# Attention units ordered by query chunk, with earlier first-chunk projections, 48-row stack transfers and maxima rows read by ScalarE

**Profile.** One profiled execution on the slowest core, in us unless ns is written; L12 is line 12 of the kernel. 1 busy time (PEld: TensorE's weight loads), 2 busy tenths in 40 slices (PEclk: granted clock), 3 DMA queues, 4 the chain that ended last, 5 costly groups with the idle time before them and its releaser, 6 DMA issues.

```text
span 298.1 us, 4782 instructions
## 1 busy us (share of the span) xinstructions
PE 269.2 (90%) x1594; PEld 153.8 (52%) x1594; DVE 202.2 (68%) x670; ACT 138.0 (46%) x232; POOL 48.4 (16%) x45
## 2 busy tenths in 40 slices
PE   0899886989698969999999999999999999999996
PEld 0746544534363313344334433342457777778996
DVE  3019899876489997999989997986448365436111
ACT  1142553343135405658984698568753433435000
POOL 0961464476400000340000000000000000000000
PEclk9999999899799966999999999999999999999999
DMA  7920000004566415796010000000000000000111
GB/s 200 351 103 0 3 0 0 1 0 147 173 180 213 123 27 142 229 334 149 2 29 3 2 3 2 0 4 0 3 0 2 0 1 2 0 0 0 55 35 55
DMA packets 13585, 19.18 MB, mean 64 GB/s; under 512 B 2600, under 2 KB 10632, under 8 KB 13560
## 3 DMA queue, kind: packets, MB, share of 16 engines
q1 hardware_dynamic: 13560, 18.87, 21.2%
HBM read 14.37 MB, written 4.19 MB: 62 GB/s over the span
## 4 chain that ended last, share of the span: by engine, by line
PE 60%; DVE 16%; issue 8%; ACT 7%; DMA 5%; SPq 3%; POOL 0%; DVEq 0%; ACTq 0%; POOLq 0%
PE pair L758 11%; PE pv L705 9%; PE bank L674 9%; PE pair L688 8%; PE bank L804 8%; DMA region_a<-in_wo_t 3%; ACT region_a L928 3%; PE pair L552 3%; DVE junk L1148 3%; PE pair L694 2%; PE pv L758 2%; SPq L461 2%; PE pair L649 1%; DVE ss L1045 1%; PE pair L768 1%
## 5 line engine op out<-in xcount | busy, mean ns | idle before, releaser
L1148 DVE CUSTOM_DVE_ANT_0 junk<-bank,cst 128x512 bf16<-128x512 f32 (+1 forms) x192 | 95.8, 552 | 12.9 <-PE bank L674 12.4
L928 ACT ACTIVATE region_a<-pair 128x1024 f32<-128x1024 f32 (+3 forms) x96 | 74.0, 814 | 43.5 <-PE pair L694 28.9
L674 PE MATMUL bank<-k_stack,q_stack 96*128 96x512 bf16 (+1 forms) x192 | 53.9, 346 | 5.2 <-DMA k_stack<-spread 2.6
L688 PE MATMUL pair<-q_stack,k_stack 99*128 99x512 bf16 (+3 forms) x192 | 51.1, 335 | 1.0 <-ACT region_a L928 1.0
L705 PE MATMUL pv<-region_a,vals 128*32 128x512 f32 (+3 forms) x384 | 40.9, 498 | 0.1
L674 PEld LDWEIGHTS bank<-k_stack,q_stack 96*128 96x128 bf16 x192 | 17.1, 100 | 44.4 <-DVE mpart L1148 30.8
L688 PEld LDWEIGHTS pair<-q_stack,k_stack 99*128 99x128 bf16 x192 | 17.7, 99 | 17.1 <-ACT region_a L928 7.6
L694 PE MATMUL pair<-later_b,ident_b 128*128 128x128 bf16 x128 | 25.2, 219 | 0.0
L804 PE MATMUL bank<-w_down_hi,hidden 128*128 128x256 f32 x128 | 23.0, 282 | 0.0
L959 ACT ACTIVATE vals<-pair 128x512 f32<-128x512 f32 x16 | 9.6, 598 | 25.5 <-PE pair L768 25.4
L804 PEld LDWEIGHTS bank<-w_down_hi,hidden 128*128 128x128 f32 x128 | 19.8, 189 | 0.0
(11 more groups left out here) (134 smaller groups left out, 416.3 us busy)
## 6 DMA issues: line engine op xcount, KB each, us to landing
spread<-region_c SPq DMA_DIRECT2D x8, 384.0 KB, 2.9
q_stack<-spread SPq DMA_DIRECT2D x48, 64.0 KB, 2.2
k_stack<-spread SPq DMA_DIRECT2D x48, 64.0 KB, 2.3
x_t<-in_xt SPq DMA_DIRECT2D x2, 512.0 KB, 9.1
region_b<-in_x SPq DMA_DIRECT2D x2, 512.0 KB, 10.1
region_c<-in_win_t SPq DMA_DIRECT2D x1, 1024.0 KB, 4.9
region_c<-in_wup_t SPq DMA_DIRECT2D x1, 1024.0 KB, 7.0
region_c<-in_wdown_t SPq DMA_DIRECT2D x1, 1024.0 KB, 11.6
```

Source lines behind the costliest of these rows:

```text
L674: nc.tensor.matmul(bank[use % RING][:, 0:keys], q_stack[0:KROWS, g, i // QT, j, i % QT * P:(i % QT + 1) * P], k_stack[0:KROWS, g, k, j, 0: ...
L688: last = nc.tensor.matmul(pair[m % 2][:, e, 0:BANK - q0], k_stack[0:KROWS + MROWS, g, b // QT, j, b % QT * P:(b % QT + 1) * P], q_stack[0: ...
L928: nc.scalar.activation(probs[:, m % PRING, :, 0:columns], pair[m % 2][:, :, 0:columns], ACT.Exp, scale=HD ** -0.5).then_inc(exp_ready, 1)
L1148: nc.vector.tensor_tensor_reduce(junk[:, use % RING, 0:keys], bank[use % RING][:, 0:keys], cst[:, mask:mask + keys], 1.0, LOWEST, ALU.add, ...
```

**Timings so far.**

| | before |
|---|---|
| time, median of 3 runs | 298.88 us (298.65 to 299.45) |
| the profiled execution's own time / its span | 299.9 us / 298.1 us |
| TensorE busy | 269.2 us (90%) |
| VectorE busy | 202.2 us (68%) |
| ScalarE busy | 138.0 us (46%) |
| GpSimd busy | 48.4 us (16%) |
| mean granted clock of TensorE | 0.971 |
| chain of waits: TensorE / VectorE / DMA | 60% / 16% / 5% of the span |

**Reference program.**

```python
x = x + spectral(layernorm(x))        # q, kv -> fft per head, unit length, cumsum over tokens, product, ifft, @ W_o.T
h0 = layernorm(x)
a = rmsnorm(h0) * ln1_w
q, k, v = (a @ W.T for W in (Wq, Wk, Wv))           # 16 heads of 16
scores = where(causal, einsum("qd,kd->qk", q, k) / 4, lowest)      # per head
attn = einsum("qk,kd->qd", softmax(scores), v) @ Wo.T
mod = 0.1 * tanh(attn @ A)
h = rmsnorm(h0) * ln2_w
gate = silu(h @ W_in.T + mod * (h @ A) @ B)
x = x + h0 + (gate * (h @ W_up.T)) @ W_down.T
```

**Modification.** Units go by query chunk: the four groups of the first chunk, then the four of the second. The tile q_stack is laid out by chunk, and the MLP's high parts, which lie in the space of the stacks, move with it. The projections go by chunk as well; the four of the first chunk (before: two) stand inside the loop of the first stage, in iterations 8 to 11, on TensorE, ScalarE and VectorE. Stacks are loaded by unit in six transfers of 48, 32 and 16 rows (before: twelve of 16 rows), q's by reading one part several times. The rows of maxima are copied out of the bank by ScalarE (before: VectorE). The model of the order starts the ring at 500 ns (before: 8500 and 15500 for the first two units).

```diff
+UNITS = [(g, c) for c in range(NC) for g in range(NG)]
+STEPS = [(unit, b, q0) for unit, (_, chunk) in enumerate(UNITS) for c, b, q0 in attention_steps() if c == chunk]
...
-FIRST_STACKS, NEXT_STACKS = 8500, 15500
+FIRST_STACKS = 500
...
-    project = 2 * NC
+    project = 2 * NI
...
-PROJECTIONS = [(hf, c, w) for hf in range(NI) for c in range(NC) for w in range(2)]
+PROJECTIONS = [(hf, c, w) for c in range(NC) for hf in range(NI) for w in range(2)]
...
-STACK_LOADS = 2 * SLOTS
+STACK_LOADS = 2 * MROWS
...
-            def load_stacks(g, c, landed):
+            def load_stacks(unit):
+                g, c = UNITS[unit]
+                sp.wait_ge(parts_out[c][g * NI // NG], 32)
                 for w, stack in enumerate((q_stack, k_stack)):
-                    for slot, part0 in enumerate((Q_PART, K_PART)[w]):
-                        sp.dma_start(stack[slot * HD:(slot + 1) * HD, g, c, :, :].rearrange("p h n -> p (h n)"),
-                                     spread[w, part0, c, g]).then_inc(landed, 16)
+                    row = 0
+                    for copies in range(MROWS, 0, -1):
+
+                        if w == 0:
+                            src = spread[w, MROWS - copies, c, g].unsqueeze(1).broadcast_to([HD, copies, G * BANK])
+                        else:
+                            src = spread[w, 0:copies, c, g].rearrange("k d n -> d k n")
+                        place = stack[row:row + copies * HD, c, g, :, :] if w == 0 else stack[row:row + copies * HD, g, c, :, :]
+                        sp.dma_start(place.rearrange("p h n -> p (h n)"), src).then_inc(stacked[unit], 16)
+                        row += copies * HD
...
-                if n == 1:
-                    sp.wait_ge(parts_out[0], 16 * 2)
-                    load_stacks(0, 0, first_stacked)
-                if n == 2 * NC - 1:
-                    sp.wait_ge(parts_out[0], 16 * 2 * NC)
-                    load_stacks(0, 1, stacked[0])
+                if n in (1, 3):
+                    load_stacks(n - 1)
+                    load_stacks(n)
 
             for un in range(NU):
-                g, c = divmod(un, NC)
-                sp.wait_ge(ring_read, UNIT_READY[un])
-                sp.dma_start(q_stack[KROWS:KROWS + MROWS, g, c, :, :],
+                g, c = UNITS[un]
+                sp.wait_ge(mrows_ready, un + 1)
+                sp.dma_start(q_stack[KROWS:KROWS + MROWS, c, g, :, :],
                              mrows[:, un % 2, :]).then_inc(max_landed[un], 16)
-                if un < NG - 1:
-                    sp.wait_ge(parts_out[(un + 1) * NI // NG], 16 * 2 * NC)
-                    for half in range(NC):
-                        load_stacks(un + 1, half, stacked[un + 1])
+                if un < 2:
+                    for half in range(2):
+                        load_stacks(NG + 2 * un + half)
                 if un == 1:
...
-                if n == NT:
-                    project_part(0)
                 if 0 <= n - 2 < NT:
                     turn_prod(n - 2)
                 if 0 <= n - 1 < NT:
                     cumulate(n - 1)
-                if n == NT + 2:
-                    project_part(1)
-
-            for n in range(EARLY, 2 * NC):
-                project_part(n)
+                if 0 <= n - NT < 2 * NI:
+                    project_part(n - NT)
...
+            def read_rows(use):
+                u = USES[use][0]
+                act.wait_ge(pe_ring, use + 1)
+                if u >= 2:
+                    act.wait_ge(max_landed[u - 2], 16)
+                nc.scalar.copy(mrows[:, u % 2, :], bank[use % RING][0:MROWS * G, :]).then_inc(mrows_ready, 1)
...
+                if kind == RING_USE and USES[n][1] is None:
+                    read_rows(n)
...
-                if n == NT + 2:
-                    other_parts(0)
-
-            for n in range(1, 2 * NC):
-                other_parts(n)
+                if 0 <= n - NT < 2 * NI:
+                    other_parts(n - NT)
...
-                if n is None:
-                    dve.wait_ge(pe_ring, number + 1)
-                    if of >= 2:
-                        dve.wait_ge(max_landed[of - 2], 16)
-                    nc.vector.tensor_copy(mrows[:, of % 2, :], bank[number % RING][0:MROWS * G, :])\
-                        .then_inc(ring_read, 1)
-                else:
+                if n is not None:
                     maxima(number)
```

More of the change, by code:

```diff
@@ L91, in score_chunks, with diagonal, last_of_unit @@
             for j in range(G) for i in range(c * tiles, (c + 1) * tiles) for k in range(c + 1)]
-STEPS = attention_steps()
+UNITS = [(g, c) for c in range(NC) for g in range(NG)]
+STEPS = [(unit, b, q0) for unit, (_, chunk) in enumerate(UNITS) for c, b, q0 in attention_steps() if c == chunk]
 NSTEP = len(STEPS)
+UNIT_STEPS = [max(n for n, (unit, _, _) in enumerate(STEPS) if unit == un) + 1 for un in range(len(UNITS))]
+def diagonal(n):
+    unit, b, _ = STEPS[n]
+    return b * P >= UNITS[unit][1] * BANK
+def last_of_unit(n):
+    return n + 1 in UNIT_STEPS
 CHUNKS = [score_chunks(c) for c in range(NC)]
@@ L107, in ring_uses @@
     for u in range(NU):
-        for n in range(len(CHUNKS[u % NC])):
+        for n in range(len(CHUNKS[UNITS[u][1]])):
             uses.append((u, n))
@@ L115 @@
 USES = ring_uses()
+MAXIMA_DONE = [sum(n is not None for _, n in USES[:use + 1]) for use in range(len(USES))]
 UNIT_READY = [USES.index((u, None)) + 1 for u in range(NU)]
 RING_USE, PAIR, WEIGH, PROJECT, VALUES = "ring use", "pair", "weigh", "project", "values"
-FIRST_STACKS, NEXT_STACKS = 8500, 15500
+FIRST_STACKS = 500
 def attention_order():
     handoff, dma = 100, 2500
-    stacks = {0: FIRST_STACKS, 1: NEXT_STACKS}
+    stacks = {0: FIRST_STACKS}
     pe = act = 0.0
@@ L137, in attention_order @@
     use = m = step = tile = 0
-    project = 2 * NC
+    project = 2 * NI
     never = float("inf")
-    while step < NG * NSTEP:
+    while step < NSTEP:
         at_use = at_pair = at_weigh = at_project = at_values = never
@@ L148, in attention_order @@
             at_values = parts_done if tile == 1 else 0
-        elif m < 2 * NG * NSTEP:
-            g, n = divmod(m // 2, NSTEP)
+        elif m < 2 * NSTEP:
             if m < PRING or (m - PRING) // 2 in weighed:
-                at_pair = max(landed.get(g * NC + STEPS[n][0], never), exp_done.get(m - 2, 0))
+                at_pair = max(landed.get(STEPS[m // 2][0], never), exp_done.get(m - 2, 0))
         if 2 * step + 1 in exp_done:
-            at_weigh = max(exp_done[2 * step + 1], pv_free if STEPS[step % NSTEP][1] == 0 else 0)
+            at_weigh = max(exp_done[2 * step + 1], pv_free if STEPS[step][1] == 0 else 0)
         start, _, kind = min((max(pe, at), rank, kind) for rank, (at, kind) in enumerate((
@@ L164, in attention_order @@
                 u, n = USES[use]
-                keys = CHUNKS[u % NC][n][3]
+                keys = CHUNKS[UNITS[u][1]][n][3]
                 pe = start + keys * 0.42
                 dve = max(dve, pe + handoff) + 70 + keys * 1.04
-                if n == len(CHUNKS[u % NC]) - 1:
+                if n == len(CHUNKS[UNITS[u][1]]) - 1:
                     dve += 500
@@ L185, in attention_order @@
             order.append((kind, m))
-            c, b, q0 = STEPS[m // 2 % NSTEP]
-            pe = start + 2 * (BANK - q0) * 0.42 + (110 if b * P >= c * BANK else 0)
+            _, _, q0 = STEPS[m // 2]
+            pe = start + 2 * (BANK - q0) * 0.42 + (110 if diagonal(m // 2) else 0)
             buffer_free = weighed[(m - PRING) // 2] if m >= PRING else 0
@@ L193, in attention_order @@
             order.append((kind, step))
-            c, b, q0 = STEPS[step % NSTEP]
+            _, _, q0 = STEPS[step]
             pe = start + (BANK - q0) * 1.83
             weighed[step] = pe
-            if b == (c + 1) * BANK // P - 1:
+            if last_of_unit(step):
                 act = max(act, pe + handoff) + 480
@@ L210, in split_turns @@
 def split_turns():
-    return {ORDER.index((PAIR, 2 * NSTEP * (1 + p // 4) + 4 + 3 * (p % 4))): p for p in range(SPLITS)}
+    return {ORDER.index((PAIR, 2 * UNIT_STEPS[len(UNITS) - 4 + p // 4] + 4 + 3 * (p % 4))): p for p in range(SPLITS)}
 HIGH_TURNS = split_turns()
-PROJECTIONS = [(hf, c, w) for hf in range(NI) for c in range(NC) for w in range(2)]
-FIRST_TURN = NG * NSTEP - 7
-EARLY = 2
-STACK_LOADS = 2 * SLOTS
+PROJECTIONS = [(hf, c, w) for c in range(NC) for hf in range(NI) for w in range(2)]
+FIRST_TURN = NSTEP - 7
+STACK_LOADS = 2 * MROWS
 class Counted:
@@ L335, in seq_preln_kernel @@
         rest = sb("rest", [P, 2, BANK])
-        q_base, q_stack = next_base(), sb("q_stack", [P, NG, NC, G, BANK], BF16)
+        q_base, q_stack = next_base(), sb("q_stack", [P, NC, NG, G, BANK], BF16)
         k_base, k_stack = next_base(), sb("k_stack", [P, NG, NC, G, BANK], BF16)
@@ L375, in seq_preln_kernel @@
         w_in_hi = placed("w_in_hi", [P, NI, F], q_base)
-        w_up_hi = placed("w_up_hi", [P, NI, F], k_base)
```

(137 more changed lines are left out.)

**Estimate beforehand.** TensorE sets the pace from about 120 us, so only its earlier losses can be won: 5.4 + 4.1 + 2.6, less 1.5, is 10.6 us, most of it expected. Forecast 289 us, between 284 and 296 us.

**After the run.** The edit cost 6.3% of the run time.

The changed kernel took 317.54 us (median of 4 runs, 316.78 to 318.95) against 299.16 us before: a ratio of 1.0629, with a 95% interval of 1.0583 to 1.0674. It is 18.4 us slower. The profiled execution took 316.89 us, with a span of 315.1 us and a mean granted clock of 0.946. TensorE is busy as long as before (269.9 us), so the loss is idle time. Where single executions of a kernel were over 1.5% slower than its fastest one, the ratio leaves them out; this concerns only the kernel with the rows ahead of bulk (four of its ten executions, 302.4 to 304.46 us).

A forecast was written before the change was run, and what follows sets the result against it.

The forecast's parts named there:

- the idle time that it counted as won: TensorE before 120 us: 5.4 us idle in two stretches, plus 2.6 us of smaller gaps; slow clock another 4.1 us.
- strongest way to the other side: Third unit's maxima rows queue behind 3 MB of MLP weights, TensorE stalls; with a worse first stage, about 301 us.
- The ring should start some 6 us sooner: Before the first score: stack issue per unit falls from 6.5 to about 3.2 us and parts come earlier.
- Two more projections' parts ... lengthen the first stage by an estimated 1.5 us: First stage: two more projections' parts on VectorE cost an estimated 1.5 us, taken off the gain.
- The gap at 104 us should close: TensorE, 104 to 112 us, busy 5.20 of 8 us: small units first make pairs available sooner.
- The 2.6 us of smaller gaps: TensorE's smaller gaps, counted in the sum of time to win at 2.6 us.
- TensorE's total work: Over the whole kernel, the total of TensorE's work does not change; only its idle time and slow clock can be won.
- the early idle time: TensorE at 72 to 80 us, busy 5.36 of 8 us, idle 2.64 us just before the first score at 79.17 us.
- VectorE's eight copies: VectorE loses eight copies of 0.68 us, which it needs to keep up.

The follow-up runs named there:

- the kernel with the rows ahead of bulk: Changed kernel with ring start at 9000 ns, MLP weights after the fourth unit's rows, and SyncE sending needed maxima rows before stacks and stores: 300.26 us, ratio 1.0002.

**Why the prediction was wrong.**

The prediction was 289 us, faster by 10 us. The measured time is 317.54 us, 18.4 us slower than before. Two steps failed: a stall that the prediction named was given too little weight, and it cost 11.4 us; and the idle time that it counted as won was not won, so that even without that stall the kernel took 306.15 us, 7.0 us more than before.

**The main cause.** A small urgent send stood behind large ones that nobody was waiting for. The kernel issues all its transfers from SyncE, one after another. Attention goes by units, and TensorE can make a unit's final scores, its pairs, only when the unit's rows of maxima have landed in the stack of q. After the change the third unit's rows (12 KB) leave right behind 3 MB of MLP weights, at 118.54 us, and TensorE can go on at 127.95 us, just after the weights have landed (127.6 us); it stands 8.1 us, and then works at half clock (granted clock 0.50 from 124 to 132 us). With the weights alone issued two units later, that wait went and the kernel took 306.15 us: 11.4 of the 18.4 us. Before the change the sends were in the same order, but the unit ahead was a large one (32 score chunks, of the second 512 queries) whose pairs kept TensorE busy until the rows had landed. Putting the small units (16 chunks) together took that cover away: the last pair ahead starts 10.0 us before the third unit's first, against 0.4 us before the change. The prediction named this very mechanism as its strongest way to the other side, at about 301 us, which is 12 us above its forecast and holds a worse first stage too, and gave a slower outcome a chance of 0.09. So the stall's price was not far off, and the step that failed is the weighing: the 11.6 us of the weights' landing had been read from the trace, as had the shortness of the small units, and they were not set against each other.

**"The ring should start some 6 us sooner".** The first score came at 80.81 us, 1.6 us later than before (79.17 us). This step took the issue of a unit's stacks to be halved and their parts to come earlier. The halved number of transfers did shorten their issue: three take 1.8 to 1.9 us, so a unit's six take 3.7 us against 6.5 us (3.2 us was forecast). But the parts were not earlier: the first store of parts left at 70.73 us, against 66.81 us before. GpSimd had its third part of the first projection behind its own last tile of the first stage, and made it at 69.48 us though the second part was done at 60.0 us. With that moved forward alone the first score came at 76.05 us, 3.1 us before that of the kernel before, half of the 6 us forecast, and the time fell by 3.6 us to 313.98 us. The projections were moved earlier on three engines, but not on the fourth.

**"Two more projections' parts ... lengthen the first stage by an estimated 1.5 us".** The last tile of the first stage's output was copied at 68.55 us against 64.61 us before: 3.9 us, mis-sized by 2.4 us. How much of this is VectorE's was not separated.

**Idle time that moves.** In the changed kernel TensorE stands 8.9 us before the first score, with projections behind that could run. With them put ahead the wait fell to 1.2 us and the time stayed (318.12 us): TensorE stood 4.8 us for the rows of the first unit instead. With the weights moved as well the time was 305.78 us, against 306.15 us with the weights moved alone: again nothing, and 6.7 us of waiting for those rows, which SyncE issued 5.4 us after they were ready, behind stacks and stores. Only with the rows put ahead of that bulk too did the time fall, to 1.0002 of the kernel before (0.9962 to 1.0043; 300.26 us as the median of all ten executions). So the loss is gone once nothing large stands ahead of the rows of maxima: 11.4 us by the weights, and some 6 us by stacks and stores together with the order of TensorE's program. Whether the sends alone would have done for these 6 us, without that order, was not tried.

**"The gap at 104 us should close".** There TensorE has used up the pairs of a small unit while VectorE still takes the 32 chunks of maxima of the first large one. The gap moved to where the first large unit now stands, and VectorE is still the longer of the two. Before, TensorE was busy 5.20 and 7.84 us in the two stretches of 8 us from 104 us, at clocks of 0.64 and 0.72: 3.0 us idle and 4.1 us given away by the clock, 7.0 in all. With the weights later, it was busy 5.90 and 8.00 us in the two from 140 us, at 0.62 and 0.74: 2.1 and 4.3 us, 6.4 in all. In the best kernel, with the weights later, the rows ahead of stacks and stores and GpSimd's third parts sooner, the three from 124 us hold 2.4 and 4.3 us, 6.7 in all (7.21, 6.44 and 8.00 us busy, at 0.95, 0.50 and 0.91). The prediction counted nearly 7 us as won here, of the 12.1 us that it added up before it took off 1.5. That they stayed is about as much as the best kernel, at 296.15 us, falls short of 289. The 2.6 us of smaller gaps in the sum stand on no row shown, and no run tells whether they were won.

**What held.** TensorE's total work did not change (269.9 against 269.2 us), and the early idle time could be won: in that best kernel TensorE is busy 7.36 and 7.90 of 8 us in 68 to 84 us at full clock, against 8.00 and 5.36 us before, at a clock of 0.79 in the second stretch. VectorE's eight copies did go to ScalarE at 0.57 us each; no run tried that alone, so its part is open, as is that of the 48-row transfers.

**What to carry to other kernels.**

When work is reordered, go through the list of sends too: for each small transfer that an engine will wait for, add up the bytes ahead of it in its queue and set their landing time against the work that the waiting engine has left at that point. Moving a step earlier on some engines brings nothing if one engine in its chain still has it at the old place of its program. And an idle stretch is only won if what follows was waiting for it: with a wait of 8.9 us brought down to 1.2 us the kernel took 318.12 us, against 317.54 us with it.

**What the runs showed of the hardware.**

SyncE's issue is a cost of its own: in the changed kernel a transfer of a stack took about 0.6 us of its time whether it held 64 or 192 KB (three in 1.80 us), and in the kernel before one of 64 KB took 0.45 us (six in 2.73 us), so that half the number of transfers did not take half the time. With the ring and the weights both later, the stacks and stores ahead of it held back a ready 12 KB row by 5.4 us with no weights in the queue.

TensorE's granted clock was at its lower level, 0.50, in the stretches that hold the end of its two longest waits behind the start, and the work right after them: from 76 to 84 us, with a wait of 8.9 us until 80.81 us, and from 124 to 132 us, with one of 8.1 us until 127.95 us. So a hole cost more than its length: around the hole of 8.1 us, the clock gave away 0.4 + 2.0 us more (3.82 us busy at 0.90 and 4.05 us at 0.50, from 116 to 132 us).

The Trainium skill says in "DMA: Bandwidth & Descriptors", section "Issuing engines are not separate DMA queues", that transfers issued from other engines share the same DMA engines and that this saves only the issuing time; no run here sent the rows from another engine, so that remedy stays untried.
